# The sums of combine weights taken from a column of ones in the experts' outputs

### What does this kernel compute?

```python
comb1 = softmax(logits1.reshape(b, G, g, E1 * S1), -1)
...
out2 = einsum('bGkpd,bGksp->bGksd', o, comb2)
out = einsum('bGPd,bGgP->bGgd', out2.reshape(b, G, E1 * S1, d), comb1)
```

### Which lines change?

`o2_d`, `os_`, `oS` and the tiles of `combine` get rows of 193 numbers. The last number of a row is 1.0: in `os_` it is written once, at the start of `experts`, and in the tiles `lm` and `exd` before each use. The products of `combine` are 193 columns wide, and the last column of each result is the sum of the exponentials. The products with a separate column of ones are gone; the reciprocals are taken tile by tile, four numbers to a partition.

```diff
+XW = D + 1
...
-    o2_d = nc.dram_tensor("o2_d", (NB // 2, NE, NS, 2, GQ, D), F32).ap()
+    o2_d = nc.dram_tensor("o2_d", (NB // 2, NE, NS, 2, GQ, XW), F32).ap()
...
-    os_ = [sb(f"os{i}", [P, NR, D]) for i in two]
-    oS = sb("oS", [P, TE, D])
+    os_ = [sb(f"os{i}", [P, NR, XW]) for i in two]
+    oS = sb("oS", [P, TE, XW])
...
+        for t in os_:
+            v.memset(t[:, :, D], 1.0)
...
+            if i >= 4:
+                v.memset(o2[i][:, :, D], 1.0)
-            v.tensor_tensor(o2[i], bank[BACK_BANKS[i % 4]][:, 0:2 * D].rearrange("p (t d) -> p t d", t=2),
+            v.tensor_tensor(o2[i][:, :, 0:D], bank[BACK_BANKS[i % 4]][:, 0:2 * D].rearrange("p (t d) -> p t d", t=2),
...
     def _(pe):
-        pe.wait_ge(c_rz, 1)
         pe.wait_ge(g["late"], 32 * NP)
         for n in range(NP):
-            for b in two:
-                for r in two:
-                    at = (n * 2 + b) * R + r
-                    ins = nc.tensor.matmul(bank[7][:, at:at + 1], cT[:, 2 * n + b, r * P:(r + 1) * P], ones[:, :],
-                                           start=True, stop=True)
-        ins.then_inc(c_mm, 1)
-        for n in range(NP):
-            if n == 3:
-                pe.wait_ge(c_rz, 2)
...
-                        ins = nc.tensor.matmul(bank[2 * (n % 4) + b][32 * q:32 * q + 32, r * D:(r + 1) * D],
+                        ins = nc.tensor.matmul(bank[2 * (n % 4) + b][32 * q:32 * q + 32, r * XW:(r + 1) * XW],
...
-        v.reciprocal(rz[:, :, :, :].rearrange("p n b r -> p (n b r)"), bank[7][:, 0:Z]).then_inc(c_rz, 1)
...
+            if n >= 4:
+                dve.wait_ge(c_ev, n - 3)
+            v.reciprocal(rz[:, w, :, :], t[:, :, :, D]).then_inc(c_rz, 1)
+            dve.wait_ge(c_rz, n + 1)
             for b in two:
                 for r in two:
                     row = h2[:, 2 * n + b, r, :]
-                    ins = v.scalar_tensor_tensor(row, t[:, b, r, :], rz[:, n, b, r:r + 1], row, ALU.mult, ALU.add)
+                    ins = v.scalar_tensor_tensor(row, t[:, b, r, 0:D], rz[:, w, b, r:r + 1], row, ALU.mult, ALU.add)
```

More of the change, by code:

```diff
@@ L1300, in experts @@
     av = sb("av", [P, NHC + 2, ROWS])
-    os_ = [sb(f"os{i}", [P, NR, D]) for i in two]
-    oS = sb("oS", [P, TE, D])
+    os_ = [sb(f"os{i}", [P, NR, XW]) for i in two]
+    oS = sb("oS", [P, TE, XW])
     o2 = [os_[i // 2][:, 2 * (i % 2):2 * (i % 2) + 2, :] for i in range(4)]
-    o2 += [t[:, :, :].rearrange("p j n -> p (j n)")[:, 0:2 * D].rearrange("p (t d) -> p t d", t=2) for t in lm + exd]
+    o2 += [t[:, :, :].rearrange("p j n -> p (j n)")[:, 0:2 * XW].rearrange("p (t d) -> p t d", t=2) for t in lm + exd]
     s_zero = sem("b1_cleared")
@@ L1657, in back @@
             for t in two:
-                ins = mm(bank[BACK_BANKS[i % 4]][:, t * D:(t + 1) * D], cmT[:, 2 * i + t, :], oS[:, 2 * i + t, :], start=True, stop=True)
+                ins = mm(bank[BACK_BANKS[i % 4]][:, t * D:(t + 1) * D], cmT[:, 2 * i + t, :], oS[:, 2 * i + t, 0:D], start=True, stop=True)
             ins.then_inc(x_mm, 1)
@@ L1819, in down @@
                             dve.wait_ge(s_o2[2 * e + j], (2 * k) * 16)
-            v.tensor_tensor(os_[e % 2][:, 2 * i:2 * i + 2, :], bank[4][:, 0:2 * D].rearrange("p (r d) -> p r d", r=2),
+            v.tensor_tensor(os_[e % 2][:, 2 * i:2 * i + 2, 0:D], bank[4][:, 0:2 * D].rearrange("p (r d) -> p r d", r=2),
                             b2b[:, e, :].unsqueeze(1).to_broadcast([P, 2, D]), ALU.add).then_inc(o_ev, 1)
@@ L2065, in combine @@
     STORED = 16 * 2 * NE
[L2066 to L2069, removed]
+    o2 = sb("o2b", [P, NP, 2 * GQ, XW])
+    rz = sb("rzb", [P, 4, 2, R])
     h2, cT = late_views(g["arena"])
@@ L2073, in combine @@
     loaded = [(sem(f"loaded{i}"), 0) for i in range(4)] + [(s, STORED) for s in g["o2_stored"]]
-    c_mm, c_rz, c_ev = sem("tokens_mm"), sem("ones_and_rz"), sem("tokens_out")
+    c_mm, c_rz, c_ev = sem("tokens_mm"), sem("tokens_rz"), sem("tokens_out")
     block = ctx.enter_context(nc.Block())
@@ L2114, in _ @@
         v = nc.vector
-        v.memset(ones[:, :], 1.0).then_inc(c_rz, 1)
-        dve.wait_ge(c_mm, 1)
-        v.reciprocal(rz[:, :, :, :].rearrange("p n b r -> p (n b r)"), bank[7][:, 0:Z]).then_inc(c_rz, 1)
-        dve.wait_ge(c_rz, 2)
         dve.wait_ge(g["late"], 32 * NP)
         for n in range(NP):
-            t = pair[n % 4][:, :].rearrange("p (b x) -> p b x", b=2)[:, :, 0:R * D].rearrange("p b (r d) -> p b r d", r=R)
-            dve.wait_ge(c_mm, n + 2)
+            w = n % 4
+            t = pair[w][:, :].rearrange("p (b x) -> p b x", b=2)[:, :, 0:R * XW].rearrange("p b (r d) -> p b r d", r=R)
+            dve.wait_ge(c_mm, n + 1)
+            if n >= 4:
+                dve.wait_ge(c_ev, n - 3)
+            v.reciprocal(rz[:, w, :, :], t[:, :, :, D]).then_inc(c_rz, 1)
+            dve.wait_ge(c_rz, n + 1)
             for b in two:
```

### What did one profiled run look like?

How to read it: one execution, slowest core, us unless ns; L and a number is a source line. 1 busy time by engine, 2 the same in 40 slices (tenths; PEclk the granted TensorE clock), 3 DMA queues, 4 the chain that set the end, 5 groups by cost and what they waited for, 6 DMA issues and landing times. The chain is left out here.

```text
span 1436.3 us, 27471 instructions
## 1 busy us (share of the span) xinstructions
PE 1294.1 (90%) x9624; PEld 1072.2 (75%) x9624; DVE 928.6 (65%) x1848; ACT 741.6 (52%) x1552; POOL 501.6 (35%) x431
## 2 busy tenths in 40 slices
PE   4399999999788877899999999999999999998878
PEld 2266666666455566788889898898888888887776
DVE  7728988888868867557557556565566476562216
ACT  5366666666268854635544635546455455453200
POOL 2613555555532232333332422423323323321100
PEclk9999999999899999999999999999999999999968
DMA  2000000000035560433624526326236336236868
GB/s 46 0 2 24 24 24 24 24 21 15 23 107 165 167 188 15 126 88 87 187 70 134 155 75 168 111 73 189 80 86 187 87 84 186 85 102 206 242 259 324
DMA packets 154664, 152.90 MB, mean 106 GB/s; under 512 B 26960, under 2 KB 147056, under 8 KB 154576
## 3 DMA queue, kind: packets, MB, share of 16 engines
q1 hardware_dynamic: 150224, 145.45, 34.4%
q10 hardware_dynamic: 4352, 6.29, 1.2%
HBM read 95.07 MB, written 41.94 MB: 95 GB/s over the span
## 5 line engine op out<-in xcount | busy, mean ns | idle before, releaser
L2005 POOL TENSOR_TENSOR x_w1l<-x_w1r,x_w1h 128x1024 fp32r<-128x1024 f32 x64 | 152.6, 2385 | 247.8 <-ACT x_w1h L1880 247.8
L1951 ACT ACTIVATE x_gl<-pair,x_b1T 128x512 f32<-128x512 f32 x128 | 88.0, 687 | 237.4 <-PE pair L1624 237.3
L1804 DVE SCALAR_TENSOR_TENSOR x_av<-pair,x_b1T,x_gl 128x512 f32<-128x512 f32 x128 | 95.9, 750 | 154.3 <-ACT x_gl L1951 153.7
L1640 PE MATMUL pair<-x_w2r,x_av 128*128 128x192 f32 x1024 | 178.6, 328 | 6.9 <-DVE x_av L1804 6.3
L1640 PEld LDWEIGHTS pair<-x_w2r,x_av 128*128 128x128 f32 x1024 | 167.5, 191 | 9.6 <-DVE x_av L1804 8.0
L1620 PE MATMUL pair<-x_sAh,x_w1h 128*128 128x512 f32 x256 | 111.4, 435 | 10.0 <-POOL x_w1l L2005 7.3
L1621 PE MATMUL pair<-x_sAl,x_w1h 128*128 128x512 f32 x256 | 101.5, 397 | 0.0
L1622 PE MATMUL pair<-x_sAh,x_w1l 128*128 128x512 f32 x256 | 101.2, 395 | 0.0
L1623 PE MATMUL pair<-x_sB,x_w1h 128*128 128x512 f32 x256 | 101.2, 395 | 0.0
L1624 PE MATMUL pair<-x_sB,x_w1l 128*128 128x512 f32 x256 | 100.8, 394 | 0.0
L869 DVE RECIPROCAL a_rden<-a_den 128x256 f32<-128x256 f32 (+1 forms) x32 | 81.5, 2547 | 3.5 <-ACT a_den L1022 3.1
(11 more groups left out here) (247 smaller groups left out, 3167.8 us busy)
## 6 DMA issues: line engine op xcount, KB each, us to landing
x_w1r<-in_L_ffn_w SPq DMA_DIRECT2D x64, 256.0 KB, 3.2
x_w1r<-in_L_ffn_w SPq DMA_DIRECT2D x128, 128.0 KB, 3.0
yn_d<-a_qp SPq DMA_DIRECT2D x16, 768.0 KB, 3.4
x_w2r<-in_L_ffn_w SPq DMA_DIRECT2D x32, 384.0 KB, 3.3
x_oS<-x_os SPq DMA_DIRECT2D x128, 96.0 KB, 2.2
c_o2b<-o_d SPq DMA_DIRECT2D x16, 768.0 KB, 15.6
arena<-yn_d SPq DMA_DIRECT2D x14, 768.0 KB, 7.6
h_d<-a_h SPq DMA_DIRECT2D x16, 384.0 KB, 2.4
```

What stands on the lines that cost most here:

```text
L1640: ins = mm(out, av[:, (NHC * e + h) % (NHC + 2), cols], w2r[e % 2][:, h, :], start=h == 0, stop=h == NHC - 1)
L1804: v.scalar_tensor_tensor(av[:, n % (NHC + 2), :], bank[n % 2][:, :], b1T[:, c:c + 1], gl[n % 2][:, :], ALU.add, ALU.mult).then_inc(u_act, 1)
L1951: f_(gl[n % 2][:, :], bank[2 + n % 2][:, :], ACT.Gelu_apprx_tanh, bias=b1T[:, c:c + 1]).then_inc(u_gl, 1)
L2005: p.tensor_tensor(w1l[j % 2][:, :, :, :].rearrange("p a c n -> p (a c n)"), w1r[j % 2][:, :, :, :].rearrange("p a c n -> p (a c n)"), w1h[ ...
```

### How long did it take before?

| | |
|---|---|
| median of 3 runs | 1438.63 us (1437.96 to 1438.88) |
| profiled execution, its own time | 1438.45 us |
| its span in the profile | 1436.3 us |
| TensorE matmul busy | 1294.1 us (90%) |
| VectorE busy | 928.6 us (65%) |
| DMA traffic | 152.90 MB, mean 106 GB/s |
| `combine`, first load issued to the end | 1381.3 to 1436.3 us |

### Did it help?

Run time went up by 0.54%.

The changed kernel takes 1444.98 us (median of 7 runs, 1441.27 to 1447.9) against 1437.96 us for the kernel before (7 runs, 1435.86 to 1438.88). The ratio is 1.0054, 95% interval 1.0045 to 1.0064: slower by 7.8 us by that ratio. The forecast was 1437.2 us, a gain of 1.4 us.

A forecast was written before the change was run, and what follows sets the result against it. The prediction took DMA loads and stores to bound the last stage: its span ends near 1434.4 against 1436.3 us, less 0.5 us for the experts' stage, net gain 1.4, so 1437.2 us; range 1434.0 to 1441.2, 8 times in 10.

The forecast's parts named there:

- the 0.5 us for the experts' stage: Experts' stage: 32 tiny memsets and 772-byte rows in every shuffle and store, mostly off TensorE's path, cost 0.5 us.
- The strongest way to slower: Odd 772-byte rows delay eight experts' shuffles, TensorE waiting 0.7 us each; last loads 3 us slower: about 1443 us; slower 0.17.
- the one-column products: Last stage: TensorE's 128 one-column products take 26.86 us, while the DMA engines are full at 421 GB/s fetching experts' outputs.
- 1.9 us of gain: Last stage: without the sums, the span ends near 1434.4 against 1436.3 us.
- loads and output stores take turns: Last stage: after four tiles, the other twelve pass at 3.04 us each, load plus store; the last lands near 1427.5.
- the end was built as products, additions and one store of 3.4 us: Behind the last tile: 1.5 to 2.5 us of products, 1.6 of VectorE and a store of 3.4 us.
- the 360 at which the stores were priced: Last stage: output stores move 360 GB/s when the engines are full, so a 0.393 MB store costs 1.09 us.
- the prediction's floor: DMA work of 31.3 plus 17.5 us from 1383, and 2 us to land: span 1433.8, time near 1435 us.

### Why was the prediction wrong?

**What it said of the place.** The prediction took the last stage as the place that decides, gave the experts' stage 0.5 us for 32 tiny memsets and for 772-byte rows in shuffles and stores "mostly off TensorE's path", and summed to 1437.2 us. It derived the 0.5 us from no row. Measured were 1444.98 us against 1437.96 us, ratio 1.0054 (1.0045 to 1.0064).

**The step that failed, and the main cause.** It is the 0.5 us for the experts' stage, which measured 9.1 us over six experts and 2.4 us more in the last stores. The main cause is the stores of the experts' outputs to memory. The change makes their rows 772 bytes long, so that rows start at any multiple of 4 bytes, in memory and in SBUF. DMA engines that had moved 334 to 363 GB/s while the stores flowed then moved 130 to 178 GB/s, at a full share. The stores landed in 5.2 to 8.8 us where they had landed in 3.0 to 3.4. The loads of the next expert's weights `w1` stand behind them: ScalarE waited 14.7 us in six waits for `w1`, of which the kernel before has none, and six experts took 615.9 us in place of 606.8. With rows padded to 208 numbers and everything else of the change in place, six experts took 606.8 us and the kernel 1433.69 us, 0.9978 of the kernel before (0.9965 to 0.9991); with 200 numbers it took 1430.94 us, 0.9939 (0.9916 to 0.9962). Conversely the kernel before, with nothing changed but a start of that tensor 4 bytes later, became slower by 5.3 us (1.0037, 1.0021 to 1.0052).

**Two sides that do not add.** Over six experts odd starts in memory alone cost about 2 us: 2.1 us in the kernel before with that tensor moved by 4 bytes, and 2.0 us in the changed kernel with its rows padded to 832 bytes in SBUF only, which took 1436.22 us, 0.9989 of the kernel before (0.9979 to 0.9998). Odd starts in SBUF alone cost nothing: with the tiles moved by 4 bytes and even rows in memory the ratio was 1.0005 (0.9996 to 1.0014). Both together, as the change has them, cost 9.1 us. The trace of the first of these kernels is of its fastest run, 4 us under its median, and may show too little; by the times, memory alone cost 5.3 us there and some 1.6 us in the second (0.9989 against 0.9978 with both sides padded), where both sides together cost some 11 us (1.0054 against 0.9978). So odd rows in memory were part of every loss, and in the changed kernel some 9 of these 11 us came only with odd rows in SBUF beside them. Whether the source of the stores or the shuffles bring that part was not separated.

**Off the path is a matter of slack.** That stores are off TensorE's path was right where they drain soon. In the stretch of one expert that was looked at, the DMA engines stayed full for 6 us from the first store on in the kernel before, and for about 8 us with rows of 208 numbers, and no `w1` was late. They stayed full for about 12 us both with 4 bytes off in memory alone and with padded SBUF rows, and ScalarE waited 7.1 and 5.8 us in all; with the change they stayed full for 14 us, and it waited 14.7 us in all. The stores share their queue and the 16 DMA engines with these loads. That the loss grows faster than the stores' slowness because the slack of the loads is used up is argued from these numbers, not shown by a run.

**The mechanism was named, but on the wrong transfer.** The strongest way to slower, as the prediction had it, was that odd 772-byte rows delay each expert's shuffles by 0.7 us and slow the last stage's loads by a tenth, for about 1443 us. That this is near the measured time is luck, and its own terms, eight times 0.7 us and 3 us for the loads, would have made 1445.8 us on top of the 1437.2. The shuffles within SBUF landed in 2.3 us against 2.2, and the last stage's loads, of 6,176-byte rows, came at 417 GB/s in the 4 us window that they had to themselves, against 421 before. The transfers that became slow are the writes to memory.

**The last stage: right mechanism, wrong size.** The prediction said that the one-column products filled time in which the DMA engines were full anyway, so that removing 26.86 us of TensorE's chain brings little. So it was: the stage went from 55.0 to 49.9 us. The forecast was 1.9 us of gain, the measured 5.1 us. Two terms were mis-sized. The sum let loads and output stores take turns, so that the last load landed 46.2 us after the first was issued; it landed after about 39 us, as the output stores fell behind. And the end was built as products, additions and one store of 3.4 us; instead the queued stores drained for 6.9 us after VectorE's last addition. Loads and stores mixed moved 395 to 422 GB/s, not the 360 at which the stores were priced, so that the DMA work took less than even the prediction's floor for it, 52.5 us between first load and end. The Trainium skill, "DMA: Bandwidth & Descriptors", section "Issuing engines are not separate DMA queues", states that transfers from all issuing engines interleave on the same 16 DMA engines. The trace agrees: output stores issued on ScalarE's queue took 11.0 us to land among the loads of the other queue, where they took 3.4 us behind them.

**Reads and writes differ.** The Trainium skill, "DMA: Bandwidth & Descriptors", section "How a descriptor splits into AXI transactions", states that a descriptor is cut at 256-byte boundaries, and that one with an uneven start also fetches the bytes between the boundary below and its start. By that, as an estimate from the page, a load row of 6,176 bytes makes 25 or 26 transactions in place of 24, and a row of 772 bytes makes four in place of the three of an even row of 768, a third more. The loads agree with a small cost, at 417 GB/s against 421. The stores paid more than a third: their rate halved, and for them the measurement decides.

### What carries over to other kernels?

A column that rides along with rows is cheap for the engines and may be dear for DMA writes: count where each row starts in memory and in SBUF, and pad. Here rows of 193 numbers lost 7.8 us, while rows of 200 and of 208 numbers, which start on multiples of 32 bytes, were faster than the kernel before (0.9939 and 0.9978). Of that gain their traces account for 3.5 and 2.8 us, by which the last stage was shorter. Padding the SBUF rows alone already took the loss away (0.9989). Before calling a store off the path, look at what stands behind it in its queue and how long that can wait; and before removing work from the engine on the chain, look at the DMA share under it, as that sets what the removal can bring.

### What did the runs show of the hardware?

- Writes of 768-byte rows to memory that start 4 bytes off landed in 5.1 to 7.7 us in place of 3.0 to 3.4 us. Rows of 800 bytes, half of which start on an odd multiple of 32 bytes, landed in 3.7 to 3.8 us, and rows of 832 bytes in 3.8 to 4.0 us.
- An odd length with an even start costs less: 772 bytes at starts 832 bytes apart landed in 4.2 to 5.2 us.
- A source in SBUF that starts 4 bytes off costs nothing by itself (1.0005, 0.9996 to 1.0014), but with rows of 772 bytes in memory, padding the SBUF rows to 832 bytes took the ratio from 1.0054 to 0.9989, some 9 us.
- Loads from memory hardly felt the odd starts: 768 KB loads 4 bytes off landed in 15.6 us as before, and 6,176-byte rows came at 417 GB/s against 421.
- A full DMA share says nothing of the rate: 1.17 stood beside 145 GB/s and 1.10 beside 363 GB/s.
